# Cross-attention: ten filler products in front of the first turning of each period

## The chip, the core and the metric

The kernel runs on one core of one Trainium2 chip. The metric is the device time of one execution in microseconds (us): lower is better. Times of several executions are compared by their median. A separate execution was profiled; its trace gives every duration used below.

## The reference

A transformer block over 2 sequences of 2048 tokens, 512 wide, with 16 heads of 32. It does self-attention, cross-attention against a short context of 154 tokens per sequence, and an MLP with a hidden width of 2048; each has a layer norm ahead of it and a residual sum behind it. The change lies in the middle part:

```python
x = x + sa                                   # sa: the self-attention's output through sa_proj_w
xn = layer_norm(x, ln1_w, ln1_b)
q = _heads(xn @ q_w.T)
k = _heads(codebook_embeds @ k_w.T)
v = _heads(codebook_embeds @ v_w.T)
attn = jnp.einsum('bhnd,bhmd->bhnm', q, k) * SCALE
bias = (1.0 - codebook_mask.astype(attn.dtype))[:, None, None, :] * -10000.0
attn = jax.nn.softmax(attn + bias, axis=-1)
ca = _merge(jnp.einsum('bhnm,bhmd->bhnd', attn, v)) @ ca_proj_w.T
```

## The kernel before

The program is a chain of phases with a barrier between them: a token phase that makes q, k and v (`qkv`), self-attention (`self`), the context's keys and values (`context`), cross-attention (`cross`), a second token phase (`late`) and the MLP (`mlp`). In a phase every engine has its own instruction list, written out by hand; each engine runs its list strictly in that order, and waits stand on the instructions as semaphores. No scheduler reorders anything.

The `cross` phase works on 8 tiles of 512 tokens. In each tile TensorE (PE) does these steps, each named after the Python function that issues it:

- `project` (L778, L780, L782): the self-attention's result times its projection weight, four blocks of 128 tokens, each 12 products of 512 columns. VectorE adds it to x (`add_projection`, L1141), takes the layer norm's statistics and writes the normed block (`norm`, L1163) into `xn`, which is the tile `cross_a_raw`. GpSimd makes the inverse root in between.
- `turn` (L792): four transposes of 128x128 that bring one quarter of the normed block into feature-major form. ScalarE copies the rounded upper part out (`high_turned`, L1033), VectorE the remainder (`low_turned`, L1169).
- `result` (L804, L806, L808): the query product. ScalarE and VectorE take it out, DMAs stack it into `cross_q`.
- `first_pass` (L823): scores of 128 tokens against 154 keys, of which VectorE takes the row maxima (`maxima`, L1184).
- `second_pass` (L840): the scores again, transposed and with the maximum taken off by two extra rows, of which ScalarE takes the exponential (`exponential`, L1055).
- `weigh` (L852) and `add_up` (L862): the exponentials times the values, and their sums.

The order is a software pipeline over periods, one period per tile. `period(t)` does the second passes of tile t, the first passes of its groups 2 and 3 and then those of the next tile, the turnings and query products of tile t+1, and the projections of tile t+2. There are seven such periods (t = 0 to 6), and a `last_period` of another form for the last tile. A period begins with eight second passes, each with a first pass behind it; after the second, fourth, sixth and eighth of them stands one turning of tile t+1. The first of these four turnings waits for all four normed blocks of tile t+1 (semaphore `xn_ready`). Their chain begins with the last projection, which stands near the end of the period before; for period 0 they are made ahead of the periods.

PSUM's eight banks are split by hand. `project`, `turn`, `result` and the turned maxima share two banks called `dense` in a fixed rotation; `dense_free(use)` waits until the use two places earlier has been read, and returns the bank. The kernel also has a helper for products whose result nobody reads (L868):

```python
def keep_busy(to, n):
    for _ in range(n):
        nc.tensor.matmul(to, w_high[:, 0, 0, 0:P], w_high[:, 0, 0], start=True, stop=True)
```

It stands already in the lead-in of the phase (12 into `first`, 8 into `second`) and in `last_period` (56 into `dense`), not in `period`.

Of the kernel before, what the change touches and what calls it, by code (L numbers as in the profile page):

```python
# [491 lines left out]
def cross_phase(nc, name, x_in, attn, proj_w, ln_w, ln_b, q_w, k_t, v, mask_rows, x_out, out):  # L492
# [34 lines left out]
    for t in range(tiles):  # L527
        has_next, has_after = t + 1 < tiles, t + 2 < tiles
# [8 lines left out]
    with ExitStack() as stack:  # L537
# [85 lines left out]
        def ge(eng, sem, value):  # L623
            if value > 0:
                eng.wait_ge(sem, value)
# [14 lines left out]
        with nc.Block() as block:  # L640
# [113 lines left out]
            def _(pe):  # L754
                def dense_free(use):
                    n = d_place[use] - d_ring
                    if n >= 0:
                        what, t, i = d_uses[n]
                        if what == "project":
                            pe.wait_ge(x_ready, SUB * t + i + 1)  # L760
                        elif what == "turn":
                            pe.wait_ge(xt_ready, chunks * t + i + 1)
                        elif what == "result":
                            pe.wait_ge(r_ready, groups * t + i + 1)
                        else:
                            pe.wait_ge(max_split, groups * t + i + 1)
                    return dense[:, (n + d_ring) % d_ring]
# [19 lines left out]
                def turn(t, c):  # L787
                    if c == 0:
                        pe.wait_ge(xn_ready, SUB * (t + 1))
                    to = dense_free(("turn", t, c))  # L790
                    for s in range(SUB):
                        mm = nc.tensor.transpose(to[:, s * P:(s + 1) * P], xn[:, s, c * P:(c + 1) * P], identity[:])  # L792
                    mm.then_inc(turn_done, 1)

                def result(t, g):
                    to = dense_free(("result", t, g))
                    if t == 0 and g == 0:
                        pe.wait_ge(w_ready, 2)
                    cols = slice(g * P, (g + 1) * P)
                    for c in range(chunks):  # L800
                        if g == 0:
                            pe.wait_ge(xt_ready, chunks * t + c + 1)
                        high, low = w_high[:, 1, c, cols], w_low[:, 1, c, cols]
                        nc.tensor.matmul(to, high, xt_high[:, c], start=c == 0, stop=False)  # L804
                        yield
                        nc.tensor.matmul(to, high, xt_low[:, c], start=False, stop=False)  # L806
                        yield
                        mm = nc.tensor.matmul(to, low, xt_high[:, c], start=False, stop=c == chunks - 1)  # L808
                        if c == chunks - 1:
                            mm.then_inc(result_done, 1)  # L810
                        yield

                def first_pass(t, g, n):
                    b, at = t // tiles_per_batch, n_items * t + items * g + n
                    h, s0 = heads * g + n // 2, n % 2 * 2
                    if n == 0:
                        pe.wait_ge(q_loaded[g], 16 * 3 * heads * (t + 1))
                        if t == 0 and g == 0:
                            pe.wait_ge(k_loaded, 64 * batches)
                            pe.wait_ge(rows_set, 2)  # L820
                    ge(pe, first_read, at - f_ring + 1)
                    for s in range(2):
                        mm = nc.tensor.matmul(first[:, at % f_ring, s * keys:(s + 1) * keys],  # L823
                                              q[0:score_rows, h, (s0 + s) * P:(s0 + s + 1) * P], k[0:score_rows, b, h],
                                              start=True, stop=True)
                    mm.then_inc(first_done, 1)

                def turn_max(t, g):
                    to = dense_free(("maximum", t, g))
                    pe.wait_ge(first_read, n_items * t + items * (g + 1))  # L830
                    nc.tensor.transpose(to[0:max_cols, 0:P], row_max[:, g * max_cols:(g + 1) * max_cols],
                                        identity[:]).then_inc(max_turned, 1)

                def second_pass(t, g, n):
                    b, at = t // tiles_per_batch, n_seconds * t + per_group * g + n
                    kt, h = n // heads, heads * g + n % heads
                    if n == 0:
                        pe.wait_ge(max_loaded[g], 32 * (t + 1))
                    ge(pe, exp_done, at - s_ring + 1)
                    nc.tensor.matmul(second[0:width, at % s_ring], k[0:exp_rows, b, h, kt * width:(kt + 1) * width],  # L840
                                     q[0:exp_rows, h], start=True, stop=True).then_inc(second_done, 1)
# [24 lines left out]
# [4 lines that stand above are left out]
                def some(work, n):  # L870
                    for _ in range(n):
                        next(work, None)
# [5 lines left out]
                def weigh_both(t, g):  # L878
                    for kt in range(n_k):
                        weigh(t, g, kt)  # L880
# [50 lines left out]
                def period(t):  # L931
                    has_next, has_after = t + 1 < tiles, t + 2 < tiles
                    for n in range(per_group):
                        second_pass(t, 0, n)
                        first_pass(t, 2, n)
                        if n % 2 == 1 and has_next:
                            turn(t + 1, n // 2)
                    work = result(t + 1, 0) if has_next else iter(())
                    for n in range(per_group):
                        second_pass(t, 1, n)  # L940
                        first_pass(t, 3, n)
                        if n == 1:
                            turn_max(t, 2)
                        if n == 2:
                            weigh_both(t, 0)
                            if t > 0:
                                add_up(t - 1, 3)
                        if n >= 2:
                            some(work, 2)
                    work = result(t + 1, 1) if has_next else iter(())  # L950
                    for n in range(per_group):
                        second_pass(t, 2, n)
                        if n == 1:
                            turn_max(t, 3)
                        if n == 2:
                            weigh_both(t, 1)
                            add_up(t, 0)
                        if n >= 2:
                            some(work, 2)
                    if has_next:  # L960
                        rest(result(t + 1, 2))
                    work = result(t + 1, 3) if has_next else iter(())
                    for n in range(per_group):
                        second_pass(t, 3, n)
                        if has_next:
                            first_pass(t + 1, 0, n)
                        if n == 2:
                            weigh_both(t, 2)
                            add_up(t, 1)
                        if n >= 2:  # L970
                            some(work, 2)
                    if has_after:
                        rest(project(t + 2, 0))
                    if has_next:
                        turn_max(t + 1, 0)
                    weigh_both(t, 3)
                    add_up(t, 2)
                    works = [project(t + 2, s) if has_after else iter(()) for s in (1, 2)]
                    spare = None if has_after else dense_free(("maximum", t + 1, 1))
                    for n in range(items):  # L980
                        if has_next:
                            first_pass(t + 1, 1, n)
                        some(works[n // 4], 3)
                        if not has_after:
                            keep_busy(spare, 2)
                    if has_after:
                        rest(project(t + 2, 3))
                    if has_next:
                        turn_max(t + 1, 1)
# [1243 lines left out]
```

## Time and profile before

| | |
|---|---|
| three runs, us | 3499.25, 3512.89, 3497.89 |
| median, us | 3499.25 |
| the profiled execution: its time, us | 3504.63 |
| its span (first to last instruction), us | 3502.8 |
| TensorE busy | 3281.3 us, 94% of the span |
| VectorE, ScalarE, GpSimd busy | 59%, 44%, 44% |
| mean granted TensorE clock | 0.963 of full |

The profiled execution lies 5.4 us above the median and 1.8 us above its own span. The profile page has the busy time of each engine, 40 slices of the span with the TensorE clock that was granted in each, and the costliest groups of instructions. The trace behind it can be asked for the waits of an engine, for the instructions of a stretch in order of time, and for the busy time and granted clock of any stretch. A clock of 1.00 stands for 2.4 GHz and 0.50 for 1.2 GHz. The length given for a matmul reaches to its modelled end, so matmuls overlap; the pace is read from the starts.

### The profile page before, as it was taken

The numbers are of one execution on the slowest core, as the hardware profiler recorded it, in microseconds if no ns is written. First come the engines' busy times: TensorE is split into PE (matmuls) and PEld (weight loads), VectorE is DVE, ScalarE is ACT, GpSimd is POOL, SyncE is SP. The second block draws the span as 40 slices with busy tenths as digits, with TensorE's granted clock in tenths as the row PEclk, the third lists the DMA queues.
The fourth block names the chain that finished last, engine by engine and source line by source line (L and its number), as shares of the span: only waits on it lengthen the run. The fifth ranks groups of instructions, "written<-read, shape, count | busy, mean of one in ns | idle before, by whom it ended". The sixth has DMA issues, their size and how long they took to land. (4 is left out here: it accounts for less than half of the span.)

```text
span 3502.8 us, 44500 instructions
## 1 busy us (share of the span) xinstructions
PE 3281.3 (94%) x16812; PEld 2133.4 (61%) x16812; DVE 2078.2 (59%) x3643; ACT 1541.9 (44%) x2826; POOL 1553.9 (44%) x495
## 2 busy tenths in 40 slices
PE   7998999999999999999999959898969599999999
PEld 5885555555555555555555346656537488888887
DVE  4444887777778777777877136767657532222222
ACT  2321566666666666666666513443434321111111
POOL 0001578878887887888788723343401000000000
PEclk9997899999999999999999979999989899999999
DMA  4446265565557556555653554433337621111110
GB/s 169 179 169 182 56 149 117 113 155 129 121 126 152 123 109 150 124 125 126 151 119 83 106 150 137 125 113 119 101 125 274 242 103 41 41 45 48 41 44 25
DMA packets 195909, 420.93 MB, mean 120 GB/s; under 512 B 33601, under 2 KB 56711, under 8 KB 176239
## 3 DMA queue, kind: packets, MB, share of 16 engines
q1 hardware_dynamic: 172399, 281.75, 26.0%
q0 software_dynamic: 18432, 134.23, 19.0%
q10 hardware_dynamic: 4864, 2.11, 0.3%
q8 instruction: 133, 2.18, 0.2%
q14 instruction: 81, 0.66, 0.1%
HBM read 154.47 MB, written 102.82 MB: 73 GB/s over the span
## 5 line engine op out<-in xcount | busy, mean ns | idle before, releaser
L1787 DVE TENSOR_REDUCE self_part_max<-self_first 128x1 f32<-128x512 f32 x2048 | 1251.0, 680 | 345.9 <-PE self_first L1622 345.7
L1575 POOL TENSOR_TENSOR self_part_sum<-self_expo 128x2048 f32<-128x2048 f32 x256 | 1185.3, 4643 | 310.2 <-DMA self_part_sum<-self_part_sum 194.9
L1737 ACT ACTIVATE self_expo<-self_second 128x512 f32<-128x512 f32 x2048 | 1039.5, 625 | 481.9 <-PE self_second L1652 468.8
L1622 PE MATMUL self_first<-self_k,self_q 96*128 96x512 f32 x2048 | 855.0, 425 | 12.6 <-DMA self_k<-k_t 12.6
L1652 PE MATMUL self_second<-self_q,self_k 98*128 98x512 f32 x2048 | 827.9, 406 | 15.2 <-DVE self_max_low L1799 7.0
L1622 PEld LDWEIGHTS self_first<-self_k,self_q 96*128 96x128 f32 x2048 | 397.7, 194 | 301.0 <-DVE self_part_max L1787 163.0
L1665 PE MATMUL self_weighted<-self_expo,self_v_sb 128*32 128x512 f32 x4096 | 499.9, 606 | 0.0
L1652 PEld LDWEIGHTS self_second<-self_q,self_k 98*128 98x128 f32 x2048 | 386.5, 189 | 184.1 <-ACT self_expo L1737 52.6
L2127 DVE CAST mlp_h_high<-mlp_h 128x512 fp32r<-128x512 f32 x128 | 54.9, 429 | 507.1 <-PE mlp_out_sum L61 506.9
L2102 ACT ACTIVATE mlp_h<-mlp_hidden_sum,mlp_b_col 128x512 f32<-128x512 f32 x128 | 88.1, 688 | 603.5 <-PE mlp_hidden_sum L61 603.5
L1665 PEld LDWEIGHTS self_weighted<-self_expo,self_v_sb 128*32 128x32 f32 x4096 | 107.9, 110 | 233.3 <-ACT self_expo L1737 126.3
L1055 ACT ACTIVATE cross_expo<-cross_second 77x512 f32<-77x512 f32 x256 | 145.3, 591 | 204.6 <-PE cross_second L840 200.9
L59 PE MATMUL mlp_hidden_sum<-mlp_xt_high,mlp_w_high 128*128 128x512 f32 x512 | 203.3, 397 | 23.8 <-DMA mlp_xt_low<-xn_t 23.8
L60 PE MATMUL mlp_hidden_sum<-mlp_xt_low,mlp_w_high 128*128 128x512 f32 x512 | 202.9, 396 | 0.0
L60 PE MATMUL mlp_out_sum<-mlp_w_low,mlp_h_high 128*128 128x512 f32 x512 | 202.4, 395 | 0.0
L61 PE MATMUL mlp_out_sum<-mlp_w_high,mlp_h_low 128*128 128x512 f32 x512 | 202.2, 395 | 0.0
L61 PE MATMUL mlp_hidden_sum<-mlp_xt_high,mlp_w_low 128*128 128x512 f32 x512 | 202.0, 394 | 0.0
L59 PE MATMUL mlp_out_sum<-mlp_w_high,mlp_h_high 128*128 128x512 f32 x512 | 201.9, 394 | 0.0
L734 POOL TENSOR_TENSOR cross_pair_sum<-cross_expo 77x2048 f32<-77x2048 f32 x28 | 128.1, 4574 | 133.9 <-ACT cross_expo L1055 133.9
L1184 DVE TENSOR_REDUCE cross_row_max<-cross_first 128x2 f32<-128x308 f32 x256 | 113.9, 455 | 89.9 <-PE cross_first L823 89.9
L823 PEld LDWEIGHTS cross_first<-cross_k,cross_q 98*128 98x128 f32 x512 | 103.1, 210 | 46.0 <-DVE cross_row_max L1184 19.3
L1580 POOL DMA_DIRECT2D self_part_sum<-self_part_sum x128 | 112.9, 882 | 41.0 <-POOL self_part_sum L1575 33.1
(176 smaller groups left out, 3879.8 us busy)
## 6 DMA issues: line engine op xcount, KB each, us to landing
self_part_sum<-self_part_sum POOLq DMA_DIRECT2D x128, 1024.0 KB, 9.0
self_k<-k_t SPq DMA_DIRECT2D x96, 256.0 KB, 11.2
self_q<-q_t SPq DMA_DIRECT2D x93, 256.0 KB, 4.9
cross_q<-cross_r_high SPq DMA_DIRECT2D x240, 64.0 KB, 2.0
qkv_x<-in_x SPq DMA_DIRECT2D x8, 1024.0 KB, 6.3
v<-qkv_v_sb SPq DMA_DIRECT2D x32, 256.0 KB, 2.1
q_t<-qkv_r_high SPq DMA_DIRECT2D x32, 256.0 KB, 2.0
q_t<-qkv_r_low SPq DMA_DIRECT2D x32, 256.0 KB, 2.3
```

Of the source, the lines that this page charges most:

```text
L59: nc.tensor.matmul(out, left_high, right_high, start=first, stop=False)
L60: nc.tensor.matmul(out, left_high, right_low, start=False, stop=False)
L61: return nc.tensor.matmul(out, left_low, right_high, start=False, stop=last)
L734: nc.gpsimd.tensor_tensor(pair_sum[0:width, g % pair_slots], expo[0:width, u], expo[0:width, u + 1], ALU.add).then_inc(pair_done, 1)
L1055: nc.scalar.activation(expo[0:width, unit % e_slots, a], second[0:width, at % s_ring], ACT.Exp, scale=scale).then_inc(exp_done, 1)
L1184: nc.vector.tensor_reduce(row_max[:, col:col + 2], first[:, at % f_ring, 0:2 * keys].rearrange("p (s k) -> p s k", k=keys), AX_X, ALU.max) ...
L1575: nc.gpsimd.tensor_tensor(to, expo[:, t % p_slots], expo[:, (t + 1) % p_slots], ALU.add).then_inc(pair_done, 1)
L1622: nc.tensor.matmul(first[:, n % f_ring], q[0:base, c % q_slots, a, s * P:(s + 1) * P], k[0:base, c // stages_per_group % 2, a, k0:k0 + TOK ...
L1652: nc.tensor.matmul(second[:, s_slot[n]], k[0:exp_rows, c // stages_per_group % 2, a, t * P:(t + 1) * P], q[0:exp_rows, c % q_slots, a], st ...
L1665: mm = nc.tensor.matmul(weighted[cols], v_sb[:, t, cols], expo[:, t % p_slots, a], start=t == 0, stop=t == n_k - 1)
L1737: nc.scalar.activation(expo[:, t % p_slots, a], second[:, s_slot[n]], ACT.Exp, scale=scale).then_inc(exp_done, 1)
L1787: nc.vector.tensor_reduce(part_max[:, a * SUB + s, k:k + 1], first[:, n % f_ring], AX_X, ALU.max).then_inc(first_read, 1)
```

## The change

In each of the seven periods, ten filler products are issued between the second first pass and the first turning of tile t+1. They go into the `dense` bank that this turning overwrites next. The wait for that bank, which the turning had, now stands on the first filler; the turning keeps its wait for the normed blocks.

```diff
--- before
+++ after
@@ -933,6 +933,8 @@
                     for n in range(per_group):
                         second_pass(t, 0, n)
                         first_pass(t, 2, n)
+                        if n == 1 and has_next:
+                            keep_busy(dense_free(("turn", t + 1, 0)), 10)
                         if n % 2 == 1 and has_next:
                             turn(t + 1, n // 2)
                     work = result(t + 1, 0) if has_next else iter(())
```

The lines behind the insertion have numbers higher by two in the kernel after; the lines named here lie ahead of it.

On PE, at the start of period 0, the row before is this (its first row turns the maxima of the lead-in; then come the period's first two second passes, each with its first pass, the first turning, and the third second pass):

```order
L831 MATMUL cross_dense<-cross_identity,cross_row_max 16x128
L840 MATMUL cross_second<-cross_q,cross_k 77x512
L823 MATMUL cross_first<-cross_k,cross_q 128x154 x2
L840 MATMUL cross_second<-cross_q,cross_k 77x512
L823 MATMUL cross_first<-cross_k,cross_q 128x154 x2
L792 MATMUL cross_dense<-cross_identity,cross_a_raw 128x128 x4
L840 MATMUL cross_second<-cross_q,cross_k 77x512
```

Between the last first pass and the turning (L792) nothing stands there. On PE at the start of period 1 the row of the change is this (the rows of L778 to L782 are the last projection of the period before):

```order
L778 MATMUL cross_dense<-cross_w_high,cross_a_high 128x512
L780 MATMUL cross_dense<-cross_w_low,cross_a_high 128x512
L782 MATMUL cross_dense<-cross_w_high,cross_a_low 128x512
L831 MATMUL cross_dense<-cross_identity,cross_row_max 16x128
L840 MATMUL cross_second<-cross_q,cross_k 77x512
L823 MATMUL cross_first<-cross_k,cross_q 128x154 x2
L840 MATMUL cross_second<-cross_q,cross_k 77x512
L823 MATMUL cross_first<-cross_k,cross_q 128x154 x2
L868 MATMUL cross_dense<-cross_w_high 128x512 x10
L792 MATMUL cross_dense<-cross_identity,cross_a_raw 128x128 x4
L840 MATMUL cross_second<-cross_q,cross_k 77x512
L823 MATMUL cross_first<-cross_k,cross_q 128x154 x2
```

The ten rows of L868 are new, and stand in the same place in all seven periods; no other row moved on any engine.

## Rows read from the trace of the kernel before

**Rows 1.** Windows, the cross phase: start:end, length, busy us (instructions), PEclk, DMA.

```profile
2056.00:2596.00 540.00, 473.61 (x2572) 316.53 (x2572) 352.42 (x687) 212.08 (x364) 184.40 (x49) 0.92 0.41 119
```

**Rows 2.** Waits of PE in the cross phase: total us, times, longest.

```profile
PE cross_dense L792 <- DVE cross_a_raw L1163: 25.0, 6, 4.2
```

**Rows 3.** Timeline, PE in period 6: start, length, then idle before in brackets.

```profile
2506.92 1.12 PE L792 MATMUL cross_dense<-cross_identity,cross_a_raw 128*128 128x128 f32 x4 [4.16 <-DVE cross_a_raw L1163]
...
2509.37 1.05 PE L792 MATMUL cross_dense<-cross_identity,cross_a_raw 128*128 128x128 f32 x4
...
2513.63 0.62 PE L792 MATMUL cross_dense<-cross_identity,cross_a_raw 128*128 128x128 f32 x4
...
2516.44 1.07 PE L852 MATMUL cross_weighted<-cross_expo,cross_v_sb 77*32 77x512 f32 x8
```

**Rows 4.** Timeline, VectorE (DVE) in the same stretch.

```profile
2501.85 0.69 DVE L1141 TENSOR_TENSOR cross_x<-cross_dense,cross_x 128x512 f32<-128x512 f32 x1 [0.53 <-PE cross_dense L782]
...
2504.95 1.92 DVE L1163 TENSOR_SCALAR cross_a_raw<-cross_x,cross_moments,cross_rstd 128x512 f32<-128x512 f32 x4 [0.63 <-POOL cross_rstd L726]
```

**Rows 5.** Windows in the same stretch; the granted clock is the third figure from the end.

```profile
2509.00:2510.00 1.00, 1.00 (x6) 0.96 (x5) 1.00 (x3) 0.74 (x2) 0.00 (x0) 0.50 0.00 0
...
2513.00:2514.00 1.00, 1.00 (x10) 0.93 (x8) 0.59 (x2) 1.00 (x3) 0.00 (x0) 1.00 0.00 0
```

**Rows 6.** Timeline, PE in period 0.

```profile
2137.57 1.05 PE L792 MATMUL cross_dense<-cross_identity,cross_a_raw 128*128 128x128 f32 x4
...
2141.71 0.61 PE L792 MATMUL cross_dense<-cross_identity,cross_a_raw 128*128 128x128 f32 x4
...
2143.30 0.61 PE L792 MATMUL cross_dense<-cross_identity,cross_a_raw 128*128 128x128 f32 x4
...
2146.09 0.64 PE L852 MATMUL cross_weighted<-cross_expo,cross_v_sb 77*32 77x512 f32 x4
```

**Rows 7.** Windows in period 0 and in the late phase.

```profile
2693.90:2697.30 3.40, 3.27 (x16) 3.27 (x17) 3.13 (x6) 2.12 (x4) 0.00 (x0) 0.50 1.05 356
2697.30:2700.00 2.70, 2.70 (x14) 2.21 (x14) 1.41 (x3) 2.70 (x5) 0.00 (x0) 1.00 1.03 400
...
2130.70:2140.94 10.24, 10.09 (x40) 8.75 (x40) 7.49 (x18) 2.86 (x5) 0.39 (x1) 0.50 0.14 51
2141.00:2146.00 5.00, 4.69 (x31) 3.57 (x29) 4.26 (x9) 4.89 (x10) 1.87 (x1) 1.00 0.20 33
```

**Rows 8.** Timeline, PE: pieces with idle time before them, lead-in and late phase.

```profile
2113.93 0.47 PE L778 MATMUL cross_dense<-cross_w_high,cross_a_high 128*128 128x512 f32 x1 [1.69 <-issue]
...
2130.43 0.50 PE L823 MATMUL cross_first<-cross_k,cross_q 98*128 98x154 f32 x2 [1.39 <-DVE cross_row_max L1184]
...
2678.47 1.97 PE L279 MATMUL late_turned<-late_identity,late_xn 128*128 128x128 f32 x16 [2.03 <-DVE late_xn L437]
...
2694.03 3.54 PE L279 MATMUL late_turned<-late_identity,late_xn 128*128 128x128 f32 x16 [2.38 <-DVE late_xn L437]
```

**Rows 9.** Timeline, PE: products of 512 columns, at half clock and at full.

```profile
2077.24 0.63 PE L778 MATMUL cross_dense<-cross_w_high,cross_a_high 128*128 128x512 f32 x1
...
2078.95 0.63 PE L780 MATMUL cross_dense<-cross_w_low,cross_a_high 128*128 128x512 f32 x1
...
2498.85 0.39 PE L778 MATMUL cross_dense<-cross_w_high,cross_a_high 128*128 128x512 f32 x1
...
2501.42 0.40 PE L782 MATMUL cross_dense<-cross_w_high,cross_a_low 128*128 128x512 f32 x1
```

**Rows 10.** Timeline, PE: first turnings of periods 1 to 3, weighing in period 2.

```profile
2196.78 1.11 PE L792 MATMUL cross_dense<-cross_identity,cross_a_raw 128*128 128x128 f32 x4 [4.16 <-DVE cross_a_raw L1163]
...
2257.85 1.11 PE L792 MATMUL cross_dense<-cross_identity,cross_a_raw 128*128 128x128 f32 x4 [4.17 <-DVE cross_a_raw L1163]
...
2290.14 2.73 PE L852 MATMUL cross_weighted<-cross_expo,cross_v_sb 77*32 77x512 f32 x16
...
2322.83 1.11 PE L792 MATMUL cross_dense<-cross_identity,cross_a_raw 128*128 128x128 f32 x4 [4.16 <-DVE cross_a_raw L1163]
```

## The prediction

> **What bounds the kernel now.** I read the views from the whole to the place. The windows first: the cross phase takes 540 us of the span, PE has work in flight for 473.6 of them, VectorE 352.4, ScalarE 212.1, GpSimd 184.4 [rows 1]. Here PE's list sets the pace and the others follow it, so time lost or won on PE counts. Its waits come next: inside the periods its largest wait by far is that of the first turning for the normed blocks, 25.0 us in six times [rows 2]. The timeline shows that each is 4.16 or 4.17 us [rows 3, 10], and VectorE's rows show why it is always as long: the last addition of a projection starts at 2501.85, the fourth normed block ends at 2506.87 (2504.95 and 1.92), and the turning starts at 2506.92 [rows 3, 4]. The wait is a chain that starts with PE's own last projection. If PE comes earlier to a period, the whole chain does. The seventh first turning, in period 0, is not among the six waits: its blocks are ready long before.
>
> The second thing to see is what comes after the wait. In the row of the first turning, four transposes have a length of 1.12 us; in that of the fourth turning, 0.62 [rows 3]. The windows give the reason: the granted clock is 0.50 in the stretch after the wait and 1.00 from 2513 on [rows 5]. PE stood idle for 4.16 us, its clock fell, and the turnings, first and second passes of the next six us ran at 1.2 GHz. That stretch is what the ten fillers can change.
>
> **What the fillers cost.** They read a weight that has been in place since the lead-in and write a bank that is overwritten anyway. They wait for that bank's last reader, the addition of the last projection, which ends at 2502.54 (2501.85 and 0.69) [rows 4]. PE's idle time begins at 2506.92 less 4.16, at 2502.76 [rows 3], so this wait is over by then. Products of 512 columns start every 0.234 us at full clock: eleven steps from 2498.85 to 2501.42. At half clock it is 0.428: four steps from 2077.24 to 2078.95 [rows 9]. In periods 1 to 6 the clock is full when the wait begins, so ten fillers take 2.34 us, end at about 2505.1, and lie wholly inside the 4.16 us. What hides them is VectorE's and GpSimd's chain, which they don't touch. 1.82 us of the wait remain. Were the fillers at half clock there, they would take 4.28 us, 0.12 more than the wait, and that is what they would cost without this cover; it is no more. Queued behind them on PE is the turning alone, which could not start earlier.
>
> In period 0 there is no wait, and the clock is low: 0.50 from 2130.70 to 2140.94 [rows 7], while the first turning starts at 2137.57 [rows 6]. Fillers from there on run at 0.428 until 2140.94, which makes 7.9 of them in 3.37 us; the other 2.1 take 0.49. That is 3.86 us on PE with nothing beside it to hide it. What follows then runs at full clock. From the first turning to the weighing this takes 8.52 us now (2137.57 to 2146.09), partly at half clock [rows 6]. At full clock I build it from the rows that ran so: 1.59 from the third turning to the fourth, and 2.79 from there to the weighing [rows 6], so three steps of 1.59 and 2.79, 7.56 us. Period 0 thus loses 3.86 and gets back 0.96: 2.9 us slower. The bounds: 4.28 (all at half clock, nothing back) and 1.38 (2.34 less 0.96).
>
> **What the fillers bring.** If the clock holds over the 1.82 us that remain idle, the same stretch in periods 1 to 6 takes 7.56 us and not 9.52 (2506.92 to 2516.44) [rows 3]: 1.96 us won per period. PE goes on from the weighing with dense products, and the next wait hangs on PE's own projection, so the gain moves on whole to the next period.
>
> Whether it holds is the open term. No row shows an idle time of 1.82 us at this place; the nearest are these [rows 8]. After 1.69 us idle the products of the lead-in went on at full clock, and after 2.03 us idle the sixteen turnings of the late phase took 1.97 us, which is full pace. After 2.38 us idle the same sixteen took 3.54, and there the clock was at 0.50 [rows 7]. Where the work around it was thin, less was enough: after 1.39 us idle among first passes the clock was down from 2130.70 on [rows 7, 8]. Here dense fillers stand in front of the idle time, as dense products do in the rows that held, but behind it come turnings and short score products, so I take it as mixed: four of six periods hold. In the other two the clock falls later, and I price that like the present fall, at no gain. From below the term is a gain in none. From above it is a loss, if the low stretch slides back onto weighing: such a fall, at the weighing of period 2, made that period 64.98 us long (2257.85 to 2322.83) where the one before took 61.07 (2196.78 to 2257.85) [rows 10], so 3.91 us.
>
> By a rule of the Trainium skill this would go worse. The page "TensorE: Matmul & The Clock Gate", section "Part 4: PE-mode transpose", says that the full clock doesn't engage for transposes, as they don't count as work in the same way. By it the turnings would hold nothing, and the sum would be that of the first rival below. In this trace the sixteen turnings of 2694.03, with nothing else on PE, began at half clock, and at their end the clock was full again [rows 7, 8]; so here they seem to count.
>
> **The sum.** Four periods at 1.96 are 7.8 us won; period 0 costs 2.9; the rest is level. That is 4.9 us less. Against the profiled execution's 3504.63 it gives 3499.7; the median of the runs shown is 5.4 lower, and against 3499.25 the same sum gives **3494.3 us**. A single measurement of this kernel spreads by some us, and I count a change under 0.5%, 17.5 us, as none. Even all six periods (11.8) stay below that.
>
> **The rivals.**
> First, slower: the clock falls after the fillers in every period. For it speaks that first passes and turnings did fall after 1.39 us idle; against it the 2.03 us that held. It is one mechanism: the remaining idle time, with thin work behind it, is still enough for the gate. Then only period 0's 2.9 us are left, and each late fall may cost up to 3.91 less the 1.96 it saves ahead of itself, 11.7 us in six. The time is 3502 to 3514, and with period 0 at its bound 3515. It decides once fewer than two of six periods hold, since 2.9 is 1.5 times 1.96.
>
> Second, the change does nothing where it should: the wait, the fall and the low stretch stay the same in the six periods, because ten fillers in 4.16 us are not seen as work, and only period 0 pays. 3502. Against it: dense products that ended 1.69 us before the next one left the clock up [rows 8], and fillers are such products.
>
> Third, more than forecast: all six hold (11.8) and the fall at the weighing of period 2, which sits where it sits only by timing, goes away (3.91); with period 0 at its lower bound this is 14.3 us, 3485. For it speaks that every later stretch moves; but a new fall is as likely as the loss of an old one.
>
> **How the numbers follow.** The forecast, three to five periods holding, has 0.66: from 3492.3 to 3496.2, and with period 0's bounds and one weighing fall more or less, 3487 to 3502. Slower by late falls 0.16, nothing in the six periods 0.12, more than forecast 0.06. The range 3486 to 3505 holds the forecast, the second rival, the near half of the first and most of the third; about 0.12 is left out. Faster by over 0.5% needs more than the third rival has and gets 0.03 for what I don't see; slower by over 0.5%, near the first rival's far end, 0.05; within 0.5% 0.92.
>
> **What would show it.** The rows of L868 rise from 76 to 146. The wait of the first turning for the normed blocks falls from 4.16 to about 1.8 us, six times, with fillers every 0.234 us ahead of it. The four transposes behind it have about 0.6 us and not 1.1, the clock reads 1.00 there, and first turning to weighing takes 7.5 to 7.8 us in most of periods 1 to 6. In period 0 the first turning starts 3.9 us after the second first pass. I am wrong if that stretch keeps 9.5 us, or if a low clock appears one step later, at the weighing, instead. The wait could also stay at 4.16 behind the fillers, if they delay VectorE or GpSimd, or what PE wins could be lost again in a wait for ScalarE's exponentials.

## The result and the profile after

| | before | after |
|---|---|---|
| median of 23 runs, us | 3499.25 | 3492.22 |
| ratio of times, 95% interval | 1 | 0.9975 (0.9967 to 0.9983) |
| the profiled execution, us | 3504.63 | 3508.27 |
| mean granted clock in it | 0.963 | 0.963 |

The ratio says 8.7 us faster (0.0025 of 3499), between 5.9 and 11.5; the medians lie 7.0 us apart. The forecast was 4.9 us, 3494.3, with no change of over 0.5%. The time came to lie where it was forecast, but by the ratio the gain is nearly twice the size. Two of the 23 runs after took 4664 and 4662 us at a mean granted clock of 0.645 and 0.646 and are left out of the ratio; no other run of any kernel here was like them, and whether the change has to do with them is not shown.

The profiled execution doesn't look like that: it took 16 us longer than its kernel's median. So the trace has to be read place by place, and not by its end. First the waits of PE in the cross phase after the change:

```profile
PE cross_dense L792 <- DVE cross_a_raw L1165: 10.5, 6, 1.8
```

The wait that stood in [rows 2] with 25.0 us is still there six times, but 1.75 us long and not 4.16. The timeline of PE in period 6 shows what stands in its place; the rows that answer to [rows 3]:

```profile
2492.49 2.60 PE L868 MATMUL cross_dense<-cross_w_high 128*128 128x512 f32 x10
2496.81 0.66 PE L792 MATMUL cross_dense<-cross_identity,cross_a_raw 128*128 128x128 f32 x4 [1.73 <-DVE cross_a_raw L1165]
...
2498.15 0.61 PE L792 MATMUL cross_dense<-cross_identity,cross_a_raw 128*128 128x128 f32 x4
...
2499.73 0.61 PE L792 MATMUL cross_dense<-cross_identity,cross_a_raw 128*128 128x128 f32 x4
...
2501.13 0.61 PE L792 MATMUL cross_dense<-cross_identity,cross_a_raw 128*128 128x128 f32 x4
...
2504.00 1.06 PE L852 MATMUL cross_weighted<-cross_expo,cross_v_sb 77*32 77x512 f32 x8
```

Ten fillers, 1.73 us of idle time, and then four turnings of 0.66 and 0.61 us. From the first turning to the weighing it is 7.19 us (2496.81 to 2504.00), where it was 9.52. The windows of the same stretch and of period 3 (columns as in [rows 1], the clock third from the end):

```profile
2495.10:2496.80 1.70, 0.00 (x0) 0.00 (x0) 1.70 (x5) 0.00 (x0) 0.00 (x0) 1.00 0.67 235
2496.81:2504.00 7.19, 6.89 (x44) 5.42 (x45) 6.50 (x14) 6.43 (x13) 1.95 (x1) 1.00 0.00 0
2313.45:2314.60 1.15, 1.15 (x9) 1.06 (x10) 0.76 (x3) 0.46 (x1) 0.00 (x0) 1.00 0.06 14
2314.70:2317.90 3.20, 3.20 (x18) 3.02 (x17) 2.71 (x6) 2.68 (x6) 0.00 (x0) 0.54 0.00 0
2318.20:2321.70 3.50, 3.30 (x20) 2.32 (x19) 2.92 (x6) 3.44 (x7) 1.92 (x1) 0.98 0.30 49
```

In period 6 PE has no work in flight for 1.7 us and the clock stays at 1.00 through the turnings. In period 3 it is at 1.00 for the first turning, falls in the middle of the second, and is back 3.4 us later. The timeline of PE in that period shows it in the lengths:

```profile
2313.45 0.66 PE L792 MATMUL cross_dense<-cross_identity,cross_a_raw 128*128 128x128 f32 x4 [1.75 <-DVE cross_a_raw L1165]
...
2317.05 1.05 PE L792 MATMUL cross_dense<-cross_identity,cross_a_raw 128*128 128x128 f32 x4
2318.95 0.61 PE L792 MATMUL cross_dense<-cross_identity,cross_a_raw 128*128 128x128 f32 x4
...
2321.74 0.64 PE L852 MATMUL cross_weighted<-cross_expo,cross_v_sb 77*32 77x512 f32 x4
```

Four of the six periods (1, 2, 4 and 6) took 7.19 us from first turning to weighing; in period 3 it was 8.29 and in period 5 it was 8.44, each with a fall like this one. In period 0, where nothing hides the fillers:

```profile
2133.84 4.07 PE L868 MATMUL cross_dense<-cross_w_high 128*128 128x512 f32 x10
2137.75 0.60 PE L792 MATMUL cross_dense<-cross_identity,cross_a_raw 128*128 128x128 f32 x4
...
2144.88 1.06 PE L852 MATMUL cross_weighted<-cross_expo,cross_v_sb 77*32 77x512 f32 x8
```

From where the turning stood before to the weighing it is now 11.04 us (2133.84 to 2144.88), against 8.52 [rows 6]: 2.5 us lost.

The clock was also low once at a weighing, a place that the prediction named as a sign of being wrong. In period 3 it was at half for 6.8 us from the weighing on:

```profile
2345.60:2352.50 6.90, 6.90 (x28) 3.06 (x21) 1.02 (x2) 0.59 (x1) 4.87 (x2) 0.51 0.48 132
```

That period, from its first turning to the next, took 64.15 us (2313.45 to 2377.60), where the others took 58.0 to 60.3. The trace before has one such place too, in period 2 with its 64.98 us [rows 10], so between these two traces it cancels. Taken over the whole piece, from the turning's old place in period 0 to the weighing of period 6, the kernel needed 370.16 us (2133.84 to 2504.00) and not 378.87 (2137.57 to 2516.44): 8.7 us less.

Why this execution was long all the same stands in its last period, of which the windows give one row for after and one for before:

```profile
2546.80:2587.60 40.80, 40.34 (x138) 21.71 (x142) 16.84 (x31) 13.11 (x23) 0.00 (x0) 0.50 0.08 26
```

```profile
2556.00:2596.00 40.00, 38.17 (x223) 19.58 (x222) 25.07 (x45) 19.34 (x35) 0.00 (x0) 1.00 0.14 44
```

In a stretch of nearly the same length PE issued 138 matmuls at half clock after, and 223 at full clock before. From the weighing of period 6 to the last weighing of the phase it took 97.00 us (2504.00 to 2601.00) and not 79.87 (2516.44 to 2596.31), 17.1 us more, which accounts for the 16 us above the median. No filler of the change stands there: of the helper's 56 products into `dense` that both kernels have, `last_period` issues 40, and `period` issues the other 16 at the end of period 6. Whether the change has to do with it is asked below.

### The profile page after: what moved, and what is told of

Same layout as the page of the kernel before. It is cut to its first block and busy times, and to the rows that moved or that the text cites. A ratio compares the mean times of both kernels' runs of the same rounds, so it can differ in the third digit from the quotient of the medians.

```text
span 3506.5 us, 44640 instructions
## 1 busy us (share of the span) xinstructions
PE 3300.1 (94%) x16882; PEld 2140.7 (61%) x16882; DVE 2076.9 (59%) x3643; ACT 1540.3 (44%) x2826; POOL 1554.4 (44%) x495
## 5 line engine op out<-in xcount | busy, mean ns | idle before, releaser
L346 ACT ACTIVATE qkv_r_high<-qkv_result 128x512 fp32r<-128x512 f32 x64 | 38.7, 604 | 209.1 <-PE qkv_result L61 209.1
```

## The experiments

The theory: the gain is the clock, which stays up over the wait in most of periods 1 to 6, and period 0 only pays. The rivals: the gain comes from period 0; any few products in the wait would do; ten already do all there is to do. Each ratio is that of the kernel to the kernel before on the same chip in the same set of runs. The microseconds are worked out from the ratio; the medians of the same runs differ from them by up to 3.1 us. The stretch is always that from a period's first turning to its weighing, in the profiled execution; before, it was 9.43 to 9.59 us.

| kernel | ratio, 95% interval | less than before, us | stretch in periods 1 to 6, us |
|---|---|---|---|
| the change, first set | 0.9975 (0.9967 to 0.9983) | 8.7 | 7.19 four times, 8.29, 8.44 |
| period 0 alone | 0.9997 (0.9986 to 1.0009) | 1.1 | 8.50 to 9.68 |
| not in period 0 | 0.9965 (0.9952 to 0.9978) | 12.3 | 7.19 five times, 8.43 |
| seventeen | 0.9945 (0.9932 to 0.9959) | 19.3 | 7.19 or 7.20, six times |
| four | 0.9987 (0.9977 to 0.9998) | 4.6 | 9.47 to 9.67 |
| seventeen, and ten in period 0 | 0.9959 (0.9946 to 0.9973) | 14.4 | 7.18 six times |
| twenty-six | 0.9996 (0.9987 to 1.0005) | 1.4 | 7.12 six times |
| ten, later in the wait | 0.9960 (0.9948 to 0.9973) | 14.0 | 7.18 or 7.19, six times |
| the change, second set | 0.9979 (0.9968 to 0.9990) | 7.4 | 7.18 or 7.19 four times, 8.30, 8.44 |

**The fillers in period 0 alone.**

```diff
+                        if n == 1 and has_next and t == 0:
+                            keep_busy(dense_free(("turn", t + 1, 0)), 10)
```

> The ten fillers stand in period 0 alone. Theory (the gain is the clock that stays up over the wait of periods 1 to 6, and period 0 only pays): slower than before by 2 to 4 us; the six waits stay at 4.16 us, first turning to weighing stays at 9.4 to 9.6 us in all six. Rival (the gain comes from period 0, whose fillers end the half clock of the lead-in or move all later stretches in time): faster by 3 us or more, about as the change.

Measured: 0.9997, from 4.9 us faster to 3.2 slower. The theory's 2 to 4 slower overlaps the interval, and a gain of 3 lies in it too; the time alone decides nothing against a small gain, but the gain of the change (5.9 at the least) is not there. The trace is clearer. Period 0 takes 11.01 us from the first filler to the weighing (2135.76 to 2146.77), and the wait is as before:

```profile
PE cross_dense L792 <- DVE cross_a_raw L1165: 24.9, 6, 4.2
```

What the theory missed is the six stretches: four were 9.30 to 9.68 us, but two took 8.50 and 8.90, in periods that this kernel doesn't touch. The windows at the two:

```profile
2258.50:2262.00 3.50, 3.28 (x15) 3.09 (x16) 2.30 (x6) 1.68 (x3) 0.00 (x0) 0.51 0.00 0
2262.00:2267.20 5.20, 4.88 (x32) 3.68 (x30) 4.41 (x10) 4.95 (x10) 1.92 (x1) 1.00 0.18 36
2316.50:2323.40 6.90, 4.37 (x18) 4.09 (x19) 4.22 (x10) 2.51 (x5) 0.52 (x1) 0.51 0.29 104
```

In period 2 the clock was down for 3.4 us and not 6.8; in period 3 it was down for 6.8, but from 2.5 us before the first turning at 2319.03, so that more of it fell into the wait. How long the clock stays down, and from when, varies with the same 4.16 us of idle time.

**Not in period 0.**

```diff
+                        if n == 1 and has_next and t > 0:
+                            keep_busy(dense_free(("turn", t + 1, 0)), 10)
```

> The ten fillers stand in periods 1 to 6 alone. Theory: faster than before by 9 to 13 us, 2.5 us better than the change, since four or more of the six stretches from first turning to weighing take about 7.2 us instead of 9.5 and period 0 doesn't pay. Rival (period 0 makes the gain): same as before or slower.

Measured: 0.9965, 12.3 us faster (7.7 to 16.8), as the theory had it; five of six stretches at 7.19. The rival that period 0 makes the gain is out. A low clock at the weighing stands in this trace twice, in periods 3 and 5, which took 63.98 and 64.08 us where the others from period 1 on took 58.9 to 60.0:

```profile
2342.20:2352.50 10.30, 10.30 (x40) 5.00 (x36) 3.16 (x5) 1.31 (x3) 6.09 (x2) 0.50 0.47 124
2465.00:2475.40 10.40, 10.40 (x40) 5.09 (x40) 3.18 (x5) 1.25 (x4) 6.17 (x2) 0.51 0.47 125
```

**Seventeen fillers, which leave almost no idle time.**

```diff
+                        if n == 1 and has_next and t > 0:
+                            keep_busy(dense_free(("turn", t + 1, 0)), 17)
```

> Seventeen fillers in periods 1 to 6, none in period 0: 17 at 0.234 us are 3.98 us of the 4.16 us wait, so PE idles under 0.3 us. Theory: no stretch can fall, all six take 7.2 us, so 6 x 2.3 = 14 us faster than before, 2 to 3 us better than ten fillers. Rival (ten fillers already do all there is to do, or the falls in two periods come from the work behind the turnings and not from the idle time that is left): as ten fillers, 9 to 12 us, with low stretches in one or two periods still.

Measured: 0.9945, 19.3 us faster (14.4 to 23.8), more than either expected. The wait is all but gone: 1.0 us in six times, by the waits of PE and by its timeline in period 6. And the clock never fell from the fillers of period 1 to the weighing of period 6, by the window below.

```profile
PE cross_dense L792 <- DVE cross_a_raw L1165: 1.0, 6, 0.2
```

```profile
2484.43 4.16 PE L868 MATMUL cross_dense<-cross_w_high 128*128 128x512 f32 x17
2488.76 0.44 PE L792 MATMUL cross_dense<-cross_identity,cross_a_raw 128*128 128x128 f32 x2 [0.17 <-DVE cross_a_raw L1165]
```

```profile
2189.50:2500.00 310.50, 300.00 (x1720) 199.49 (x1719) 228.65 (x462) 135.51 (x241) 124.80 (x32) 1.00 0.42 124
```

So the falls behind the wait did come from the idle time that ten fillers leave. What the theory's sum left out are the weighings: none had a low clock here, where the trace of ten fillers has two and that of the kernel before one. From the first turning of period 1 to the weighing of period 6 this trace has 301.90 us (2194.05 to 2495.95) and the one before 319.66 (2196.78 to 2516.44): 17.8 us less, about 14 from the six stretches and 3.9 from the weighing of period 2. That the idle time has to do with the weighings too is not shown. The six runs go from 3481.64 to 3487.24; the twelve with four fillers in the same set go from 3494.30 to 3503.45 and the twelve with fillers in period 0 alone from 3495.32 to 3513.89.

**Four fillers.**

```diff
+                        if n == 1 and has_next and t > 0:
+                            keep_busy(dense_free(("turn", t + 1, 0)), 4)
```

> Four fillers in periods 1 to 6, none in period 0: 0.94 us of the wait is filled, 3.2 us remain idle. Theory (what counts is the idle time that is left): the clock falls in most of the six, at the latest during the turnings; 0 to 5 us faster than before. Rival (any product in the wait is enough): 9 us or more, as with ten.

Measured: 0.9987, 4.6 us faster (0.7 to 8.1). The rival's 9 us is out. In the profiled execution the clock fell in all six waits, which were still 3.1 us long; the timeline of PE in period 6:

```profile
2498.68 1.19 PE L868 MATMUL cross_dense<-cross_w_high 128*128 128x512 f32 x4
2503.01 1.12 PE L792 MATMUL cross_dense<-cross_identity,cross_a_raw 128*128 128x128 f32 x4 [3.13 <-DVE cross_a_raw L1165]
2505.46 1.05 PE L792 MATMUL cross_dense<-cross_identity,cross_a_raw 128*128 128x128 f32 x4
```

The first turning has 1.12 us again, as before. This trace shows no gain in the stretches. It differs from the one before in having no low clock at a weighing: period 2 took 61.06 us (2257.62 to 2318.68) and not 64.98 [rows 10]. But neither has the trace with fillers in period 0 alone, so this need not be the four fillers' doing, and from where the 4.6 us come stays open.

**Seventeen, and ten in period 0 as in the change.**

```diff
+                        if n == 1 and has_next:
+                            keep_busy(dense_free(("turn", t + 1, 0)), 17 if t > 0 else 10)
```

> Seventeen fillers in periods 1 to 6 as before, and ten in period 0 as in the change. Theory (period 0 has no wait to hide them, ten fillers cost 3.9 us there and give 1.3 back): 2 to 3 us slower than seventeen without period 0, so 16 to 17 us faster than before; from the second first pass of period 0 to its weighing 11.0 us instead of 8.5. Rival (period 0's fillers cost nothing, as their run alone suggested with its ratio of 0.9997): the same as seventeen, 19 us faster.

Measured: 0.9959, 14.4 us faster (9.5 to 18.9), in another set than seventeen alone. The two intervals overlap, and the medians lie 16.9 and 16.2 us below their own sets' before, so the times don't settle what period 0 costs. The trace does, for the place itself:

```profile
2136.33 4.08 PE L868 MATMUL cross_dense<-cross_w_high 128*128 128x512 f32 x10
2140.24 0.60 PE L792 MATMUL cross_dense<-cross_identity,cross_a_raw 128*128 128x128 f32 x4
```

The weighing followed at 2147.37, 11.04 us after the first filler. The three kernels profiled with fillers in period 0 by then had 11.01 to 11.04 us there; those without had 8.4 to 8.7 from the turning's old place.

**Twenty-six, more than the wait holds.**

```diff
+                        if n == 1 and has_next and t > 0:
+                            keep_busy(dense_free(("turn", t + 1, 0)), 26)
```

> Twenty-six fillers in periods 1 to 6: 6.08 us of products into a wait of 4.16. Theory (the wait is the cover, and nothing beyond it is hidden): the wait is gone, the turnings start 1.9 us late, and six times that is 11.5 us of the 19 us of seventeen lost again, so 6 to 10 us faster than before; all six stretches still take 7.2 us. Rival (more dense work also keeps the clock up later, at the weighing, and pays for itself): 15 us or more.

Measured: 0.9996, 1.4 us faster (from 4.6 faster to 1.8 slower). That most of seventeen's gain is lost again is as the theory had it, and the rival's 15 us is out; but the 6 to 10 us are missed too. In the timeline of PE in period 6, the turning comes straight behind the fillers:

```profile
2500.08 6.22 PE L868 MATMUL cross_dense<-cross_w_high 128*128 128x512 f32 x26
2506.14 0.60 PE L792 MATMUL cross_dense<-cross_identity,cross_a_raw 128*128 128x128 f32 x4
```

It starts 6.06 us after the first filler; with seventeen it was 4.33 (fillers from 2484.43, turning at 2488.76). Six times 1.73 are 10.4 us of seventeen's gain. Besides, one weighing ran at half clock, and that period took 64.02 us where its neighbours took 60.5:

```profile
2412.20:2418.90 6.70, 6.70 (x31) 3.21 (x19) 1.35 (x2) 0.64 (x2) 5.20 (x2) 0.51 0.48 132
```

That is 3.5 us more. By the ratios 19.3 less 10.4 and 3.5 is 5.4, against 1.4 measured; but 19.3 has an interval of 14.4 to 23.8 and stems from another set. By the medians the two kernels lie 16.2 and 2.3 us below their own sets' before, and the 13.9 between them are the sum of these two terms. So no loss beyond them is shown.

**Ten fillers, later in the wait.** The same ten, held back until the variances are done, so that the idle time lies partly ahead of them and partly behind.

```diff
+                        if n == 1 and has_next and t > 0:
+                            spare = dense_free(("turn", t + 1, 0))
+                            pe.wait_ge(var_done, 2 * (t + 2))
+                            keep_busy(spare, 10)
```

> Ten fillers in periods 1 to 6, none in period 0, but held back by a wait for the variances, so that about 1.1 us of the idle time lies ahead of them and 0.7 us behind: as much idle time as with ten at once, in two pieces. Theory (what makes the clock fall in some periods is one long idle time next to the thin turnings): all six stretches at 7.2 us, and 14 us or more faster than before, between ten at once and seventeen. Rival (it is the total of idle time in the wait, however it is cut): as ten at once, 12 us, with a low stretch in one or two of six periods.

Measured: 0.9960, 14.0 us faster (9.5 to 18.2). The timeline of PE in period 6:

```profile
2486.01 2.54 PE L868 MATMUL cross_dense<-cross_w_high 128*128 128x512 f32 x10 [1.20 <-DVE cross_var L1160]
2488.96 0.66 PE L792 MATMUL cross_dense<-cross_identity,cross_a_raw 128*128 128x128 f32 x4 [0.42 <-DVE cross_a_raw L1167]
2490.30 0.61 PE L792 MATMUL cross_dense<-cross_identity,cross_a_raw 128*128 128x128 f32 x4
```

PE idles 1.62 us in two pieces here, where it idled 1.75 in one. All six stretches took 7.18 or 7.19 us, against five of six with ten at once outside period 0 and four of six with the change in either set. From the first turning of period 1 to the last weighing it is 381.63 us (2193.96 to 2575.59), with seventeen 381.96 (2194.05 to 2576.01). The stretches fit the theory that the place of the idle time matters, and not its sum alone, but they don't show it: in the three traces with ten at once thirteen of eighteen held, and at that share six of six come about by chance once in seven. The sums are not quite equal either, and by times the interval includes the 12.3 us of ten at once.

**The change once more.**

> The changed kernel once more, beside the others. Theory (its profiled execution was long, 3508 us, by chance, as the last period ran 41 us at half clock there): the median is again 6 to 11 us below before, and this profile has the last period at full clock or mostly so. Rival (the change itself drives the last period to half clock): that stretch is there again.

Measured: 0.9979, 7.4 us faster (3.5 to 11.2), and 3492.13 us in the profiled execution. The last period ran at full clock:

```profile
2544.00:2584.60 40.60, 38.77 (x228) 19.63 (x231) 25.67 (x46) 19.89 (x35) 0.00 (x0) 1.00 0.13 41
```

So the half clock of the first trace's last period is not the change's doing each time; none of the other seven kernels' profiles had it either. In period 0 the clock was full this time, and the fillers took only 2.34 us; the timeline of PE there:

```profile
2134.92 2.51 PE L868 MATMUL cross_dense<-cross_w_high 128*128 128x512 f32 x10
2137.26 0.60 PE L792 MATMUL cross_dense<-cross_identity,cross_a_raw 128*128 128x128 f32 x4
...
2144.38 1.07 PE L852 MATMUL cross_weighted<-cross_expo,cross_v_sb 77*32 77x512 f32 x8
```

To the weighing it was 9.46 us, so the loss there was 0.9 and not 2.5. Again four of six stretches were short, but now periods 1 and 4 were the ones that fell, not 3 and 5. So a fall isn't tied to its period; what picks the period is not shown. The low clock at a weighing is there once more, in period 5, which took 64.06 us (2433.03 to 2497.09).

## Why the prediction was right, and where its sum was off

**The bound and the place.** The wait is a chain from PE's own projection, and time won on PE moves on: right. The stretches of periods 1 to 6 became shorter, and the times with them, in every kernel that held the clock there, but for twenty-six fillers, where the overrun took most of it back.

**What hides the fillers.** They were forecast at 0.234 us each, with 1.82 us of idle time left; twenty-six of them took 6.06 us to the turning, 0.233 each, and 1.75 us were left with ten. Beyond the cover there is a price: with twenty-six the turning starts 1.73 us later. Right.

**Whether the clock holds.** Four of six periods were assumed, and both traces of the change have four of six. That it came out at just this number is luck: it was a choice between rows that held and rows that fell [rows 8]. What the experiments show is that it goes with the idle time that is left: with 3.13 us none held, with 1.75 four or five, with 1.62 in two pieces or 0.17 all six. The sign of being wrong, a low clock at the weighing instead, did appear, at one weighing in each trace of the change; the prediction had priced it as one fall more or less.

**The terms that were mis-sized.** A period that holds was put at 1.96 us; it brings 2.33 (9.52 less 7.19). The step at fault is the one that built the full-clock stretch as three steps of 1.59 us: the change's turnings follow one another after 1.34, 1.58 and 1.40 us, as the rows of period 6 give (2496.81, 2498.15, 2499.73, 2501.13), 0.45 less in three. A period that falls was put at no gain; it brings 1.2 and 1.1 (9.52 less 8.29 and 8.44), since the fall comes later and lasted 3.4 us and not 6.8, which this window of period 6 before shows, the clock third from the end:

```profile
2506.10:2513.00 6.90, 6.08 (x25) 5.65 (x26) 4.46 (x10) 3.49 (x7) 0.00 (x0) 0.51 0.03 10
```

Period 0 was put at a loss of 2.9 us; it is 2.5 in this trace. With these, four times 2.33, 2.3 and less 2.5 are 9.1 us, and 8.7 were measured, by the ratio and between the two traces alike; the forecast sum was 4.9, short of the interval's 5.9. So close an agreement is luck: both traces have one low clock at a weighing, and in the second trace of the change the same piece is 369.35 us (2134.92 to 2504.27), 9.5 less than before, with a ratio that says 7.4.

**Period 0.** The fillers took 3.9 us to the first turning, as forecast, but by another way, so the size is luck: in the first trace the clock was still full in the lead-in, and it was the fillers that ran at half, as these two windows show.

```profile
2126.00:2133.60 7.60, 5.06 (x29) 3.71 (x28) 7.17 (x24) 0.17 (x1) 1.01 (x1) 1.00 0.39 142
2133.80:2137.10 3.30, 3.30 (x11) 2.60 (x10) 0.77 (x2) 0.71 (x2) 0.00 (x0) 0.53 0.02 5
```

In the second trace of the change the half clock was absent there, and the loss was 0.9, below even the 1.38 given as the lower bound. The term varies from one execution to the next, as the falls do. The removal of this term makes ten fillers better by 3.6 us between two sets of runs; with the intervals as wide as they are, only the place in the trace shows it for certain.

**The rivals.** In the slower one the clock falls in every period. That fall comes true with four fillers, but not with ten: in four of six periods the stretch kept 1.00 with its four turnings. By the Trainium skill, page "TensorE: Matmul & The Clock Gate", section "Part 4: PE-mode transpose", which has it that the full clock doesn't engage for transposes, this rival would have been the outcome. These stretches speak against it, though other products stand between their turnings; the plainer row is that of the sixteen turnings alone, which ran at 0.50 and had 1.00 right behind them [rows 7, 8]. The second rival, no effect in the six periods, is out by the rows of period 6. The third, all six, came with other kernels: seventeen fillers, and ten later in the wait, the latter in one trace.

**What remains open.** Why the last period ran 41 us at half clock in one execution. What the 4.6 us of four fillers are. And what brings the low clock at a weighing: it is there once in the trace before, four times in the three traces with ten at once, once with twenty-six, and not in the other five.

## What to carry to other kernels

A wait that is as long in every period can be filled with products that nobody reads, and what they buy is the pace of the work behind the wait, not the wait itself. Count how much idle time they leave, and fill it nearly to its end, but not a product more than the wait covers, and none where there is no wait. Ten products next to the thin work that follows did as well as seventeen in the one trace that there is. Where the clock can fall in one execution and not in the next, compare many: one trace of this change was 16 us longer than its median for a stretch of half clock that no other trace has.

## What the runs showed of the hardware

After it has fallen, the clock can stay down over work on which PE is never idle for long: 40.34 of 40.80 us busy at 0.50 in the last period after, while the same instructions kept 1.00 in the other traces. And the same idle time of 1.75 us was followed by a fall in one or two of six periods, not the same ones in the three traces. That the spread of the runs comes from such falls is not shown: of the three kernels whose traces have no low clock in periods 1 to 6, seventeen fillers spread by 5.6 us in six runs, and the other two by 10.2 and 8.7 in five.
